# A recurrent attention kernel: a gating moved before U, GpSimd's query products moved behind the fold, half an output quarter moved before the first products

**Profile.** The page is one execution under the profiler, slowest core; times in us unless marked ns, Lnnn a source line. Parts: engine busy times, 40 slices in busy tenths (PEclk is TensorE's granted clock), DMA queues, the critical chain, the costliest instruction groups (busy, mean ns, idle before and its releaser), DMA issues.

```text
span 2268.4 us, 75165 instructions
## 1 busy us (share of the span) xinstructions
PE 2126.9 (94%) x31952; PEld 1603.9 (71%) x31952; DVE 1624.3 (72%) x3083; ACT 1190.1 (52%) x2757; POOL 1671.5 (74%) x1774
## 2 busy tenths in 40 slices
PE   3799999999999999999999999999999999999998
PEld 2677777777777777777777777777777777776644
DVE  5777777777777777778777777777777777786322
ACT  2655555555555555655555555655555556554211
POOL 2778787878778778788877778888777887887200
PEclk8899999999999999999999999999999999999999
DMA  2211110111111101111111101111111101111100
GB/s 89 50 41 36 46 34 23 37 47 32 35 46 37 46 17 39 37 46 32 35 46 37 41 15 46 37 44 34 35 46 37 32 24 46 35 39 37 45 19 19
DMA packets 57485, 86.31 MB, mean 38 GB/s; under 512 B 7488, under 2 KB 30144, under 8 KB 57152
## 3 DMA queue, kind: packets, MB, share of 16 engines
q1 hardware_dynamic: 57152, 81.50, 14.4%
HBM read 76.92 MB, written 4.55 MB: 36 GB/s over the span
## 4 chain that ended last, share of the span: by engine, by line
PE 61%; DVE 23%; ACT 9%; issue 4%; POOL 2%; DMA 0%; DVEq 0%; POOLq 0%; SPq 0%; ACTq 0%
PE ps_p L676 9%; PE ps_two L452 8%; PE ps_two L425 5%; PE ps_state L425 5%; PE ps_p L613 4%; DVE terms L1121 3%; ACT qg L794 3%; PE ps_p L586 3%; PE ps_state L637 3%; PE ps_p L621 2%; DVE blocks L1092 2%; PE ps_p L452 2%; PE ps_p L734 2%; PE ps_p L487 2%; PE ps_p L482 2%
## 5 line engine op out<-in xcount | busy, mean ns | idle before, releaser
L1367 POOL TENSOR_TENSOR Sd<-St,el 128x512 f32<-128x512 f32 x192 | 201.3, 1048 | 239.0 <-DVEq L1261 239.0
L1406 POOL TENSOR_SCALAR Kg<-idx_s,lutb 128x134 f32<-128x134 int32 x480 | 355.9, 745 | 27.1
L1240 DVE TENSOR_SCALAR Vn<-ps_p,bR 128x128 f32<-128x128 f32 x512 | 168.3, 351 | 184.0 <-PE ps_p L586 108.3
L676 PE MATMUL ps_p<-w_o,hT 128*128 128x256 f32 x1000 | 278.1, 428 | 1.6 <-ACT V L830 1.6
L1019 DVE SCALAR_TENSOR_TENSOR cacc<-ps_state,cw,cacc 128x1022 f32<-128x1022 f32 (+2 forms) x192 | 244.2, 1272 | 8.7 <-ACT cacc L767 3.9
L1019 DVE SCALAR_TENSOR_TENSOR cacc<-ps_two,cw,cacc 128x1022 f32<-128x1022 f32 (+2 forms) x192 | 244.9, 1276 | 5.3 <-DVE cacc L1019 0.5
L425 PE MATMUL ps_state<-xnT,w_qkv 128*128 128x256 f32 x1024 | 234.8, 383 | 5.9 <-DVEq L1024 5.9
L425 PE MATMUL ps_two<-xnT,w_qkv 128*128 128x256 f32 x1024 | 236.2, 384 | 0.0
L676 PEld LDWEIGHTS ps_p<-w_o,hT 128*128 128x128 f32 x1000 | 206.9, 212 | 36.4 <-issue 2.8
L425 PEld LDWEIGHTS ps_state<-xnT,w_qkv 128*128 128x128 f32 x1024 | 194.1, 192 | 32.7 <-DVEq L1024 6.3
L425 PEld LDWEIGHTS ps_two<-xnT,w_qkv 128*128 128x128 f32 x1024 | 190.6, 191 | 24.9
(11 more groups left out here) (192 smaller groups left out, 5065.8 us busy)
## 6 DMA issues: line engine op xcount, KB each, us to landing
qg<-g_scratch SPq DMA_DIRECT2D x64, 512.0 KB, 6.1
g_st<-g_scratch SPq DMA_DIRECT2D x64, 256.0 KB, 8.4
w_qkv<-in_wqkvz SPq DMA_DIRECT2D x16, 512.0 KB, 3.9
w_z<-in_wqkvz SPq DMA_DIRECT2D x16, 256.0 KB, 3.2
w_o<-in_wout SPq DMA_DIRECT2D x16, 256.0 KB, 2.9
idx_s<-in_idx SPq DMA_DIRECT2D x32, 67.0 KB, 1.9
fw_scratch<-looked_up SPq DMA_DIRECT2D x32, 67.0 KB, 2.7
Kg<-in_x SPq DMA_DIRECT2D x2, 1024.0 KB, 5.7
```

Source lines behind the costliest of these rows:

```text
L676: m = pe.matmul(bank[:, b * D:(b + 1) * D], hT[:, t, a, 1 - b, :], w_o[:, a, :], start=(a == 0), stop=(a == RATIO - 1))
L1240: dve.tensor_scalar(Vn[:, cur, b], bank[:, 0:P], bR[:, R.par, b, c:c + 1], None, ALU.mult).then_inc(done, 1)
L1367: pool.tensor_tensor(Sd[:, :, :, :], St[:, c % 2, :, :, :], el[:, R.par, :, :, c].unsqueeze(3).broadcast_to([P, BB, RATIO, P]), ALU.mult). ...
L1406: m = pool.tensor_scalar(slots[k], idx_s[:, :], float(k), lutb[:, k:k + 1], ALU.is_equal, ALU.mult)
```

**Timings so far.**

- Time, median of 3: 2268.04 us (2266.7 to 2269.03)
- The profiled execution, its own time: 2270.24 us
- Its span: 2268.4 us
- Mean granted TensorE clock: 0.973 of full
- PE busy: 2126.9 us (94%)
- DVE busy: 1624.3 us (72%)
- POOL busy: 1671.5 us (74%)
- ACT busy: 1190.1 us (52%)
- Chain that ended last: PE 61%, DVE 23%, ACT 9%, issue 4%, POOL 2%

**Task.**

```python
mixed_qkvz = einsum('bsd,od->bso', x, W_qkvz)          # q, k, v, z
qkv = silu(causal_conv(qkv, conv_w, taps=4))
g = cumsum over the chunk of -exp(A_log) * softplus(a + dt_bias); beta = sigmoid(b)
q, k = rmsnorm(q) * HD**-0.5, rmsnorm(k) * HD**-0.5
decay = where(tril, exp(g_i - g_j), 0)
M = where(stril, (k*beta) @ k.T * decay, 0)
T = inverse(eye + M)                                   # 64x64, one for each chunk and head
v_c, k_cumdecay = T @ (v*beta), T @ (k*beta*exp(g))
for each chunk:                                        # 8 of them, in order
    attn  = q @ k.T * decay
    v_new = v_c - k_cumdecay @ state
    out   = (q*exp(g)) @ state + attn @ v_new
    state = state*exp(g_last) + (k*exp(g_last-g)).T @ v_new
h = norm_w * rmsnorm(out) * silu(z)
s = h @ W_out.T
result = x + s * silu(ffn(xn))                         # the ffn's weights are table look-ups
```

**Modification.** It makes three moves, and adds or drops no arithmetic. VectorE's `gated(last, 2)` goes from between the two halves of U to in front of both. GpSimd's first `scale_q` goes behind the wait for `base`, the semaphore that the fold into `blocks` raises first, where the second one already was. On TensorE, the first batch of the output quarter ("out", 1) goes from behind the first products of level 4 to in front of them, behind ("out", 0); the second batch stays where the quarter was.

```diff
@@ TensorE, invert
                 if R.before() is not None:
                     for t in range(1 if R.nxt else 3):
                         outputs(R, "out", R.before(), t)
+                    if R.nxt:
+                        outputs(R, "out", R.before(), 1, (0,))
                 for n, lv in enumerate(LEVELS):
                     pe.wait_ge(s["xs"], R.at(1 + 2 * n, 0, 4))
@@ TensorE, beside
                     for t in (OUT_AT if R.nxt else OUT_LAST).get((lv, half), ()):
-                        outputs(R, "out", R.before(), t)
+                        outputs(R, "out", R.before(), t, (1,) if t == 1 else (0, 1))
@@ TensorE
-            def outputs(R, kind, of, t):
-
-                if t == 0:
-                    pe.wait_ge(s["ld_wo"], of.h * 16 + 16)
-                pe.wait_ge(s["normed_o"], of.at(t + 1, 0, 4))
-                bank, filled = wait_open(pe, R, kind, t)
-                for b in range(BB):
+            def outputs(R, kind, of, t, batches=(0, 1)):
+
+                bank, filled = ps[R.use(kind, t)[0]], full[R.use(kind, t)[0]]
+                if 0 in batches:
+                    if t == 0:
+                        pe.wait_ge(s["ld_wo"], of.h * 16 + 16)
+                    pe.wait_ge(s["normed_o"], of.at(t + 1, 0, 4))
+                    wait_open(pe, R, kind, t)
+                for b in batches:
                     for a in range(RATIO):
                         m = pe.matmul(bank[:, b * D:(b + 1) * D], hT[:, t, a, 1 - b, :], w_o[:, a, :],
                                       start=(a == 0), stop=(a == RATIO - 1))
-                m.then_inc(filled, 1)
+                if 1 in batches:
+                    m.then_inc(filled, 1)
@@ VectorE
             def begin(R, last=None):
 
+                if last is not None:
+                    gated(last, 2)
                 dve.wait_ge(s["dec_pool"], R.at(0, 7, 7))
                 for i in range(2):
                     bank, _ = wait_full(dve, R, "kkq", i)
@@
-                    if i == 0 and last is not None:
-                        gated(last, 2)
                 dve.wait_ge(s["u_c"], R.at(2, 0, 2))
                 small_blocks(R)
@@ GpSimd, body
                 norm(R, 3)
                 if R.nxt:
+                    pool.wait_ge(s["base"], R.following().at(1, 0, 23))
                     scale_q(R, 0)
-                    pool.wait_ge(s["base"], R.following().at(1, 0, 23))
                     scale_q(R, 1)
```

**Effect.** The edit saved 3.8% of the run time.

The changed kernel takes 2180.16 us (median of 4, 2178.86 to 2181.63) where the kernel before, on the same chip, takes 2267.37 us (median of 4, 2265.0 to 2269.03). The ratio is 0.9616, with a 95% interval of 0.96 to 0.9633: 87 us faster. The forecast was 2222 us, with a range of 2205 to 2241.

What follows compares the result with a forecast made beforehand. TensorE, busy 94% of the span, was taken as the bound, with a 1.85 us stall before level 4. VectorE about 1.3 us earlier plus the half quarter were taken as 1.5 us a round: 2268 - 46 = 2222 us, range 2205 to 2241.

Steps and rivals of the forecast that it cites:

- I take 1.5 us a round, over 31 rounds 46 us: Whole kernel: the three moves together shorten each round by 1.5 us, taking 2268 us to 2222 us.
- The fold's length is contention with GpSimd, worth 0.75 us: VectorE's 1.52 us fold beside GpSimd's query products: excess is contention, some 0.75 us comes back, less about 0.1 us.
- The gating leaves the path, worth 0.65 us: VectorE, key products to fold: 0.75 us of gating fits the 1.54 us idle before U, taking 0.65 us off.
- The two moves simply add up: VectorE's path to the small inverses: gating and fold savings together make VectorE about 1.3 us earlier.
- Half an output quarter fills the rest of the stall, and what comes back is capped by the taps: TensorE before level 4: 0.95 us fills the remaining stall; taps' 3.89 us bank use keeps gain near VectorE's.
- GpSimd's later start stays hidden: GpSimd's look-ups start about 1.2 us later, hidden by its wait of up to 4.8 us at the first decayed state.

**Why the prediction missed, and what made the kernel faster.**

The measured gain of 87 us has two causes of nearly equal size, a clock that no longer falls and a shorter schedule; the forecast of 46 us held the second alone.

**The clock, about 40 us, which the prediction had no term for.** Each round TensorE stood idle 1.85 us for VectorE's small inverses, and in 24 of 30 rounds the granted clock then fell from 2.4 to 1.2 GHz for 3.41 us, with TensorE at work again: 24 x 3.41 / 2 = 41 us by estimate. With the stall cut to 0.17 us there was no such fall, and the mean clock went from 0.973 to 0.992. That it is the filled stall, and not the work moved, was shown by adding useless matmuls to the stall of the kernel before: more work, 2229.2 instead of 2268.7 us, clock 0.992, and a round as long as one that had kept its clock (62.92 and 62.91 us). The Trainium skill, "TensorE: Matmul & The Clock Gate", Part 1, says that the throttled clock is the default and that activity releases it; the trace agrees, with 0.50 from 0.7 us behind a stall of 1.85 us and 1.00 behind one of 0.17 us.

This is the step that failed: "I take 1.5 us a round, over 31 rounds 46 us" counted what is moved on the engines' paths, and took the matmuls' lengths as given, which left some 40 us of clock at nothing. The profile before told of it, with a mean clock of 0.973 of full; its output matmuls took 428 ns, and the same ones 386 ns in the changed kernel.

**The schedule, about 48 us (87.2 - 39.5), forecast as 46.** A round without a fall of the clock went from 62.91 to 61.25 us. The sum of the steps came near, though one of them stood on weak ground and another had the place half wrong. Point by point:

- *The fold's length is contention with GpSimd, worth 0.75 us.* Right, on weak ground: the two instructions it was measured against, the gating and the taps, each read one operand from PSUM, and the fold reads both from SBUF, so the comparison could not tell the fold's form from contention. With GpSimd's query products held back behind the fold and nothing else changed, the fold went from 1.61 to 0.75 us, and the kernel took 2206.0 us, 23 us less than the one with the useless matmuls, at the same clock. The Trainium skill, "SBUF — State Buffer", "Who interferes with whom", says that a VectorE instruction with two inputs in SBUF contends with a GpSimd instruction that reads SBUF; the trace agrees for the fold (0.86 us longer), and U, which has one of its inputs in PSUM, takes 0.69 us with or without GpSimd beside it.
- *The gating leaves the path, worth 0.65 us.* The size was right, 22 us (2206.0 to 2183.6 us) beside the query products' move, 0.7 us a round. The place was only half right: it brings U's second half forward, and with it ScalarE's key copies that TensorE's transposes wait for, so that VectorE and TensorE both come 0.7 us earlier and the stall ahead of the first products of level 4 stays at 1.05 us.
- *The two moves simply add up.* They do so only together. The gating alone gave 12 us (2257.1 against 2269.5 us), because an instruction two behind the fold then started at the beginning of one of the query products and took 1.50 instead of 0.50 us; the stall grew to 2.37 us, and the clock still fell in 21 rounds of 30. Holding the query products back until the fold is through is what makes the gating worth its 0.7 us, and lets the clock stay up as well.
- *Half an output quarter fills the rest of the stall, and what comes back is capped by the taps.* The cap was right, and stricter than said. Alone, the move gave 40 us (2228.8 against 2268.7 us), as much as useless work in the same place: all of it clock. TensorE gave the 0.95 us back in waits of 0.6 us for the bank that the convolution taps read and twice 0.3 us. Beside the other two moves its worth, 3 us, is within the intervals.
- *GpSimd's later start stays hidden.* Right: its longest wait at a decayed state fell from 4.8 to 1.9 us, so it still comes early, and VectorE waits no more for the decayed states than before (17.8 us in 19 rounds, both times).

Taken in this order the parts are clock 39.5, query products 23.2, gating 22.4 and half quarter 3.4 us. They are differences of neighbouring times, so their sum, 88.5 us, proves nothing; it is 1.3 us above the 87.2 measured because the kernel before took 2268.7 us on the chip of these runs and 2267.4 us on that of the comparison. The order matters for the clock: the half quarter alone or the query products alone keep it up, the gating alone does not.

Left open: why 6 of the 30 rounds before kept their clock with the same stall, and what lies between a stall of 1.05 us, with no fall, and one of 1.85 us. The traces show two things on it. The rounds spared come at a regular beat: the fall began 0.6 to 0.9 us behind the stall's end in one round, some 0.3 us later in each that followed, up to 1.7 to 1.9 us, and the next round had none. And a longer stall did not bring more of them: 21 falls with 2.37 us, 24 with 1.85 us.

**What to carry to other kernels.**

Look at the granted clock by stretches around each regular stall of TensorE before pricing a change to it: a stall of 1.85 us cost nearly as much again in 3.4 us at half clock behind it, and filling half of it with anything, useless work too, gave that back. Where a VectorE instruction with both operands in SBUF takes twice what its size suggests, look for a GpSimd instruction beside it, and hold that back until the critical one is through. A move that lets two engines come earlier together shortens the round without shortening the stall between them, so a stall's length is no measure of what such a move is worth.

**What the runs showed of the hardware that was not expected.**

A VectorE instruction with two SBUF operands was stretched by what ran on GpSimd beside it, not by a fixed factor: the same fold took 0.75, 1.08 or 1.6 us in three kernels, and one half its size took 0.50 or 1.50 us, beside the same GpSimd products of 1.27 us each. What decides is how much of the running product is left when the VectorE instruction starts: it loses that, less 0.2 us. In 28 rounds each of the kernel before and of the one with the gating moved alone, the fold ended 0.55 us behind that product's end, and the half-size instruction 0.29 us behind. In the changed kernel no product runs while the fold does, and the half-size instruction starts when 0.2 us of one is left (1063.02, the product ending at 1063.23), so it keeps its 0.50 us; that is a matter of timing, and not of its form. GpSimd pays as well: the product that starts while the half-size instruction runs takes 1.45 instead of 1.27 us, and the one that started while the fold ran, with the gating moved alone, took 1.73 us.

Adding 0.95 us of useless matmuls a round made the kernel 1.75% faster.
